# Attention kernel on eight cores: inverse norms once per unit with clip and Newton step on GpSimd, an unswapped sine product, a root's square on ScalarE, and a new written order on every engine

### What does this kernel compute?

```python
qkv = h @ wqkv
q, k, v = split, 8 heads of 64
q = q / clip(norm(q, axis=-1), 1e-12) * q_scale          # the same for k
q = q * cos * scale + rotate_half(q) * sin * scale       # rotate_half: (-x2, x1)
k = k * cos / scale + rotate_half(k) * sin / scale
o = softmax over a window of up to 65 keys of (8 q k) @ v
x = x + o @ wo
h = shift_token(x)
h = (h - mean) / sqrt(var + 1e-5) * ln_g + ln_b
a, g = split(h @ w1 + b1)
x = x + (a * gelu(g)) @ w2 + b2
```

### What does the change do?

- qk_clip, qk_na, qk_nb and qk_nc act once per unit on both tiles (32 values a row), on POOL; qk_ln and qk_r once per unit on ACT. A new ACT step qk_r2 squares the root with a factor (a half of the square), so that the Newton step is one product, one addition of a constant and one product.
- rot_w is one instruction of 1024 elements with no swap; the swap of halves is in the add (rot), in how it reads the sine product.
- c_r2 on ACT squares the feed-forward's root; c_nb is gone.
- In SP's queue the first sequence's rows come first and winT third; cTs goes to ACT's queue ahead of wmods.
- The ORDER of every engine is new. Steps by engine, before and after: on ACT pT 27 and 23, kT 14 and 11, qT 12 and 11, oT 6 and 7, c_hi 0 and 3, b_h 3 and 2, qk_ln and qk_r 16 and 8 each, qk_r2 0 and 8, c_r2 0 and 8; on DVE pT 5 and 9, kT 2 and 5, qT 4 and 5, oT 10 and 9, c_hi 8 and 5, c_lo 4 and 3, h_lo 4 and 6, b_h 1 and 2, rot 4 and 7, s_norm 5 and 1, q_unit 1 and 2, wq_lo 2 and 1, c_nb 8 and 0; on POOL rot 12 and 9, s_norm 11 and 15, q_unit 15 and 14, h_lo 4 and 2, c_lo 4 and 5, wq_lo 0 and 1. Table loads are 19 in both. PE has the same steps, other banks, and 75 idle products ahead of steps instead of 60.

```diff
 "tensor": before, from q_proj1.7, and after
-        pT_mm10.4@0 pT_mm11.4@6 s_mm0.5@1 oT_mm0.4@0 s_mm1.5@5 q_proj0.7@3 oT_mm1.4@0 q_proj1.7@1 qT_mm1.6@0 wo_mm.4@7
-        qT_mm0.6@5 kT_mm1.6@6 kT_mm0.6@7 c_mean.4@0 pT_mm00.5@5 v_proj1.6@3 pT_mm01.5@6 c_var.4@7 pT_mm11.5@5
-        pT_mm10.5@4 s_mm0.6@1 oT_mm0.5@4 oT_mm1.5@3 qT_mm0.7@4 s_mm1.6@5 kT_mm0.7@3 wo_mm.5@4 s_mm0.7@2 pT_mm00.6@7
+        pT_mm10.4@6 pT_mm11.4@1 kT_mm0.5@3 c_down.3@7 s_mm0.5@2 s_mm1.5@6 oT_mm0.4@1 oT_mm1.4@0 q_proj0.7@4
+        q_proj1.7@1 wo_mm.4@0 v_proj0.6@3 pT_mm01.5@6 qT_mm0.6@7 v_proj1.6@4 kT_mm1.6@0 pT_mm00.5@7 c_mean.4@3
+        kT_mm0.6@6 pT_mm10.5@5 pT_mm11.5@7 qT_mm1.6@0 c_var.4@6 s_mm0.6@4 oT_mm1.5@7 oT_mm0.5@0 s_mm1.6@2 qT_mm0.7@0
+        v_proj1.7@6 kT_mm0.7@7 wo_mm.5@1 s_mm0.7@4 kT_mm1.7@1 qT_mm1.7@2 pT_mm00.6@3 pT_mm01.6@6 s_mm1.7@1 pT_mm11.6@3
...
 "vector": after, unit 7's projections
+        q_unit1.6 rot_u0.7 rot_w0.7 qk_ss0.7 s_rec1.5 x_attn.4 qk_ss1.7 rot_u1.7 rot_w1.7 v_sb1.6 rot1.7 s_max0.6
...
 "gpsimd": after, its end
+        qk_nc.6 k_unit0.6 s_norm0.5 q_unit0.6 k_unit1.6 s_norm1.5 qk_clip.7 rot0.7 qk_na.7 qk_nb.7 qk_nc.7 q_unit0.7
+        k_unit0.7 q_unit1.7 k_unit1.7 s_norm0.6 s_norm1.6 c_lo.4 s_norm0.7 s_norm1.7 c_lo.6""",
...
-            sp.dma_start(cTs[:], cT).then_inc(sig["c_in"], 16)
             sp.dma_start(x_row[:, 0], x[0]).then_inc(sig["row_in0"], 16)
             sp.dma_start(idf[:], ident).then_inc(sig["ident_in"], 16)
+            sp.dma_start(winT[:], w_inT).then_inc(sig["win_in"], 16)
...
+            act.dma_start(cTs[:], cT).then_inc(sig["c_in"], 16)
             act.dma_start(wmods[:, 0:2 * D], wmod[:, 0:2 * D]).then_inc(sig["wmod_in"], 16)
-            act.dma_start(winT[:], w_inT).then_inc(sig["win_in"], 16)
...
+            def norm_ln(u):
+                act.wait_ge(sig["qk_newton"], 4 * u + 1)
+                f(lnss[:], ss[:], ACT.Ln, scale=float(2 ** NORM_SHIFT)).then_inc(sig["qk_ln"], 1)
+            def norm_square(u):
+                act.wait_ge(sig["qk_r"], u + 1)
+                if u >= 1:
+                    act.wait_ge(sig["qk_newton"], 4 * u)
+                f(nwt[:], rn[:, u % 2], ACT.Square, scale=HALF_ROOT).then_inc(sig["qk_r2"], 1)
...
+            def c_root_square(u):
+                b = u % SEQS
+                act.wait_ge(sig["c_rstd"], u + 1)
+                f(cnwt[:, b, :], crstd[:, b, :], ACT.Square).then_inc(sig["c_r2"], 1)
...
-                for half in range(2):
-                    a, b = slice(32 * half, 32 * half + 32), slice(32 - 32 * half, 64 - 32 * half)
-                    last = v.tensor_tensor(both(qk_w[:, t, :])[:, :, :, a],
-                                           two(f"q_proj{t}", u).rearrange("p j (h d) -> p j h d", h=HEADS)[:, :, :, b],
-                                           rot[:, u // SEQS, t, 2:4, a].unsqueeze(2).broadcast_to([128, 2, HEADS, 32]), ALU.mult)
-                last.then_inc(sig[f"rot_w{t}"], 1)
+                v.tensor_tensor(both(qk_w[:, t, :]), two(f"q_proj{t}", u).rearrange("p j (h d) -> p j h d", h=HEADS),
+                                rot[:, u // SEQS, t, 2:4, :].unsqueeze(2).broadcast_to([128, 2, HEADS, DH]), ALU.mult)\
+                    .then_inc(sig[f"rot_w{t}"], 1)
...
-                dve.wait_ge(sig[f"qk_newton{t}"], 4 * u + 4)
+                dve.wait_ge(sig["qk_newton"], 4 * u + 4)
...
+            def clip(u):
+                pool.wait_ge(sig["qk_ss0"], u + 1)
+                pool.wait_ge(sig["qk_ss1"], u + 1)
+                g.tensor_scalar(ss[:], ss[:], 1e-24, None, ALU.max).then_inc(sig["qk_newton"], 1)
+            def newton_a(u):
+                pool.wait_ge(sig["qk_r2"], u + 1)
+                g.tensor_tensor(nwt[:], ss[:], nwt[:], ALU.mult).then_inc(sig["qk_newton"], 1)
+            def newton_b(u):
+                pool.wait_ge(sig["qk_newton"], 4 * u + 2)
+                g.tensor_scalar(nwt[:], nwt[:], -1.5, None, ALU.add).then_inc(sig["qk_newton"], 1)
+            def newton_c(u):
+                pool.wait_ge(sig["qk_newton"], 4 * u + 3)
+                g.tensor_tensor(rn[:, u % 2], nwt[:], rn[:, u % 2], ALU.mult).then_inc(sig["qk_newton"], 1)
...
-                g.tensor_tensor(qk_u[:, u % 2, t, :], qk_u[:, u % 2, t, :], qk_w[:, t, :], ALU.add).then_inc(sig[f"rot{t}"], 1)
+                g.tensor_tensor(halved(qk_u[:, u % 2, t, :]), halved(qk_u[:, u % 2, t, :]), halved(qk_w[:, t, :])[:, :, ::-1, :],
+                                ALU.add).then_inc(sig[f"rot{t}"], 1)
```

More of the change, by code:

```diff
@@ L62 @@
[L62 to L71, removed]
@@ L132 @@
[L132 to L138 removed]
+        b_tanh.0 b_gate.0 b_tanh.1 b_dt.0 b_decay.0 b_tanh.2 b_dt.1 b_decay.1 b_xs.0 b_dt.2 b_gate.1 b_decay.2
@@ new lines @@
+    "gpsimd": """
+        b_xh.0 b_xh.1 b_xh.2 rot_set.0 rot_set.1 b_xh.3 rot0.0 qk_clip.0 qk_na.0 qk_nb.0 qk_nc.0 k_unit1.0 q_unit1.0
+        k_unit0.0 q_unit0.0 qk_clip.1 rot0.1 qk_na.1 qk_nb.1 qk_nc.1 rot1.1 s_norm1.0 k_unit1.1 q_unit0.1 q_unit1.1
+        s_norm0.0 qk_clip.2 rot0.2 qk_na.2 qk_nb.2 qk_nc.2 k_unit1.2 q_unit0.2 k_unit0.2 q_unit1.2 s_norm0.1 s_norm1.1
+        qk_clip.3 qk_na.3 qk_nb.3 qk_nc.3 q_unit1.3 q_unit0.3 s_norm1.2 wq_lo.1 c_lo.1 s_norm0.3 s_norm1.3 qk_clip.4
+        rot1.4 qk_na.4 qk_nb.4 c_lo.2 qk_nc.4 k_unit0.4 q_unit0.4 q_unit1.4 k_unit1.4 rot1.5 qk_clip.5 rot0.5 qk_na.5
+        qk_nb.5 qk_nc.5 h_lo.6 q_unit0.5 c_lo.3 s_norm0.4 s_norm1.4 k_unit0.5 qk_clip.6 rot1.6 qk_na.6 h_lo.7 qk_nb.6
+        qk_nc.6 k_unit0.6 s_norm0.5 q_unit0.6 k_unit1.6 s_norm1.5 qk_clip.7 rot0.7 qk_na.7 qk_nb.7 qk_nc.7 q_unit0.7
+        k_unit0.7 q_unit1.7 k_unit1.7 s_norm0.6 s_norm1.6 c_lo.4 s_norm0.7 s_norm1.7 c_lo.6""",
@@ L181, in banks @@
         bank, _, idle = place.partition("+")
+        idle, _, spare = idle.partition("~")
         idle_products[name, int(unit)] = int(idle or 0)
-        unused = [b for b in range(8) if b not in last]
-        idle_bank[name, int(unit)] = (unused[0], None) if unused else (next(iter(last)), last[next(iter(last))])
+        idle_bank[name, int(unit)] = (int(spare or 0), last.get(int(spare or 0)))
         mine = [int(bank) + k for k in range(2 if name in TWO_BANKS else 1)]
@@ L720, in b_layers_input, with norm_exp @@
                 last.then_inc(sig["b_hB"], 1)
-            def norm_ln(u, t):
-                act.wait_ge(sig[f"qk_newton{t}"], 4 * u + 1)
-                f(lnss[:, t, :], ss[:, t, :], ACT.Ln, scale=float(2 ** NORM_SHIFT)).then_inc(sig[f"qk_ln{t}"], 1)
-            def norm_exp(u, t):
-                act.wait_ge(sig[f"qk_ln{t}"], u + 1)
+            def norm_ln(u):
[6 more added lines that the diff above has]
+                f(nwt[:], rn[:, u % 2], ACT.Square, scale=HALF_ROOT).then_inc(sig["qk_r2"], 1)
+            def norm_exp(u):
+                act.wait_ge(sig["qk_ln"], u + 1)
                 if u >= 2:
-                    act.wait_ge(sig[f"q_unit{t}"], u - 1)
-                    act.wait_ge(sig[f"k_unit{t}"], u - 1)
-                f(rn[:, u % 2, t, :], lnss[:, t, :], ACT.Exp, scale=-0.5, bias=biases[:, 1:2]).then_inc(sig[f"qk_r{t}"], 1)
+                    for t in range(TILES):
+                        act.wait_ge(sig[f"q_unit{t}"], u - 1)
+                        act.wait_ge(sig[f"k_unit{t}"], u - 1)
+                f(rn[:, u % 2], lnss[:], ACT.Exp, scale=-0.5, bias=biases[:, 1:2]).then_inc(sig["qk_r"], 1)
             def q_copy(u, t):
@@ L1296, in b_residual_h @@
                 g.tensor_tensor(x1, x1, scan_work(u)["rstd"], ALU.add).then_inc(sig["b_xh"], 1)
-            step = {"rot_set": rotation_tables, "b_xh": b_residual_h, "wq_lo": wq_low, "h_lo": h_low, "c_lo": c_low}
+            step = {"qk_clip": clip, "qk_na": newton_a, "qk_nb": newton_b, "qk_nc": newton_c, "rot_set": rotation_tables, "b_xh": b_residual_h, "wq_lo": wq_low, "h_lo": h_low, "c_lo": c_low}
             for t in range(TILES):
```

182 lines of the change are left out of this document (78 added, 104 removed).

### What did one profiled run look like?

One profiled execution on the slowest core, in us unless ns is written; L12 is line 12 of the kernel. 1 busy time (PEld: TensorE's weight loads), 2 busy tenths in 40 slices (PEclk: granted clock), 3 DMA queues, 4 the chain that ended last, 5 costly groups with the idle time before them and its releaser, 6 DMA issues. The chain is left out here.

```text
span 205.5 us, 5617 instructions; the slowest of 8 cores (204.0 to 205.5 us)
## 1 busy us (share of the span) xinstructions
PE 189.7 (92%) x1940; PEld 144.8 (70%) x1940; DVE 183.0 (89%) x394; ACT 173.5 (84%) x512; POOL 92.3 (45%) x79
## 2 busy tenths in 40 slices
PE   7797899889599999899999999999997999999992
PEld 5464577657488778596786787777776877877771
DVE  1878889999997989999979999999999999776795
ACT  5598999999958997999799599999896999797930
POOL 1010078279951579371084196598298633000010
PEclk9999999999959999999999999999999999999999
DMA  5997310200100002000000220020000200200011
GB/s 110 203 297 290 99 59 0 51 3 18 33 3 5 2 2 54 0 3 0 5 0 3 53 51 3 3 53 0 3 0 5 56 0 0 54 3 0 3 51 51
DMA packets 4908, 8.37 MB, mean 41 GB/s; under 512 B 1041, under 2 KB 2706, under 8 KB 4882
## 3 DMA queue, kind: packets, MB, share of 16 engines
q1 hardware_dynamic: 4594, 7.76, 14.1%
q10 hardware_dynamic: 288, 0.26, 0.6%
HBM read 5.40 MB, written 0.52 MB: 29 GB/s over the span
## 5 line engine op out<-in xcount | busy, mean ns | idle before, releaser
L754 ACT ACTIVATE prob<-ps,nmax 128x128 f32<-128x128 f32 x128 | 45.3, 404 | 2.7 <-DVE nmax L1080 2.7
L1284 POOL TENSOR_TENSOR qk_u<-qk_u,rn 128x512 f32<-128x512 f32 x27 | 29.5, 1115 | 20.5 <-DVE rn L1066 20.5
L754 ACT ACTIVATION_READ_ACCUMULATOR prob<-ps,nmax 128x1 f32 x128 | 31.2, 244 | 0.0
L1276 POOL TENSOR_TENSOR qk_u<-qk_u,qk_w 128x1024 f32<-128x1024 f32 x12 | 28.9, 2414 | 3.1 <-DVE qk_w L1118 3.1
L1288 POOL TENSOR_TENSOR prob<-prob,lrec 128x1024 f32<-128x1024 f32 x11 | 21.2, 1926 | 7.5 <-DVE lrec L1087 7.5
L1080 DVE TENSOR_REDUCE nmax<-ps 128x8 f32<-128x1024 f32 x16 | 19.5, 1220 | 2.8 <-PE ps L511 2.8
L479 PE MATMUL ps<-idf,qk_u 128*128 128x128 f32 x128 | 19.8, 291 | 1.0 <-POOL qk_u L1284 0.6
L1118 DVE TENSOR_TENSOR qk_w<-ps,rot 128x512 f32<-128x512 f32 x32 | 20.3, 675 | 0.0
L1048 DVE TENSOR_REDUCE ss<-qk_sq 128x16 f32<-128x1024 f32 x16 | 19.4, 1210 | 0.6 <-ACT qk_sq L700 0.6
L520 PE MATMUL ps<-idf,prob 128*128 128x128 f32 x128 | 19.2, 283 | 0.7 <-ACT prob L754 0.7
L1106 DVE TENSOR_TENSOR qk_u<-ps,rot 128x1024 f32<-128x1024 f32 x16 | 19.4, 1214 | 0.5 <-ACT qk_sq L700 0.5
(11 more groups left out here) (153 smaller groups left out, 523.4 us busy)
## 6 DMA issues: line engine op xcount, KB each, us to landing
V<-V SPq DMA_DIRECT2D x16, 128.0 KB, 2.3
wq<-in_wqkv SPq DMA_DIRECT2D x2, 768.0 KB, 7.4
w1s<-in_w SPq DMA_DIRECT2D x2, 341.0 KB, 9.6
x_row<-in_x SPq DMA_DIRECT2D x4, 128.0 KB, 3.6
X<-in_xT SPq DMA_DIRECT2D x1, 512.0 KB, 7.0
wos<-in_wo SPq DMA_DIRECT2D x1, 512.0 KB, 8.1
outT<-X SPq DMA_DIRECT2D x4, 128.0 KB, 1.8
w2s<-in_w SPq DMA_DIRECT2D x1, 384.0 KB, 8.4
```

What stands on the lines that cost most here:

```text
L754: last = f(prob[:, t, h, :], ps[:, bank_of[f"s_mm{t}", u] + h // 4, o], ACT.Exp, bias=nmax[:, t, h:h + 1], accum_out=lsum[:, t, h:h + 1])
L1276: g.tensor_tensor(qk_u[:, u % 2, t, :], qk_u[:, u % 2, t, :], qk_w[:, t, :], ALU.add).then_inc(sig[f"rot{t}"], 1)
L1284: g.tensor_tensor(x, x, r, ALU.mult).then_inc(sig[f"{'qk'[which]}_unit{t}"], 1)
```

### How long did it take before?

| | us |
|---|---|
| median of 3 runs (lowest, highest) | 206.82 (206.79, 207.56) |
| the profiled execution | 207.72 |
| its span, first to last instruction, slowest core | 205.5 |
| spans of its eight cores | 204.0 to 205.5 |
| busy PE, PEld, DVE | 189.7, 144.8, 183.0 |
| busy ACT, POOL | 173.5, 92.3 |

### What happened to the run time?

The edit saved 2.7% of the run time.

The changed kernel takes 201.57 us (median of 4 runs, 201.26 to 201.91) against 207.19 for the kernel before beside it (206.79 to 207.60, 4 runs). The ratio is 0.9726, with a 95% interval of 0.9701 to 0.9750: 5.6 us less, where 5.0 was forecast. The ratios leave disturbed executions out; where a kernel's median and its ratio disagree, the ratio counts.

What follows compares the result with a forecast made beforehand. DVE, with ACT close behind, was taken to bind before 159.5 us (the cut), PE after it. Window -6.0, idle products +0.3, loads -0.3, later products +1.0 make -5.0, from 206.82 to 201.8 us; range 198.3 to 207.6.

Steps and rivals of the forecast that it cites:

- What binds: From the first projection at 25.6 to 159.5 us DVE binds (95.1% busy), ACT close behind (89.6%); afterwards PE.
- The gain of the window: Stretch from first projection to 159.5 us: DVE and ACT keep their 92.4% mean share, window 127.9 us, gain 6.0.
- rival 1: ACT binds ahead of 159.5 us and stays 89.6% full; window gains only 1.9 us, total 205.9; chance 0.16.
- The stalls: DVE's clips (4.3 us) and last Newton instructions (1.7) wait on POOL's long ones; 6.0 us of DVE's time goes.
- rival 2: DVE's 6.0 us of collisions with POOL return on longer instructions; window gains 2.8 us, total 205.0; chance 0.14.
- DVE, ACT, POOL: Whole-run busy time by engine: DVE -13.1 us, ACT -1.5, POOL +10, to 102.
- the small instructions at 0.25 us: POOL's 32 new instructions on 32 values, taken at 0.25 us each, 8.0 in all.
- The reversed add: POOL's add reading swapped blocks of 32: taken at no extra cost, 2.41 us; upper bound 27 more for nine.
- The start: Head with its loads: -0.3 us, bounds -0.9 and +0.4; a first projection later than 25.6 would break it.
- the one for the idle products: 15 more idle products on PE, almost all ahead of 25.6 us: +0.3 us, bounds nothing and 1.8.
- What gets later: Behind 159.5 us, unit 7's norm and unit products on POOL reach PE later: +1.0 us, bounds 0 and 4.
- rival 3: Norm's round trip through POOL delays PE, 1.8 us a unit, 14.6 over eight; at 45%, 208.4; chance 0.18.

Runs made afterwards that it cites:

- after_sine_in_halves: Changed kernel with the sine product issued in two instructions again; 201.73 us, ratio 0.9719.
- before_bare_root: Kernel before with the norm's clip and Newton step left out (64 DVE instructions); 202.36 us, ratio 0.9761.
- before_no_clip: Kernel before with only the norm's 16 clips left out; 205.75 us, ratio 0.9926.
- after_wmods_first: Changed kernel with the two loads of ACT's queue swapped, wmods first and cTs second; 201.99 us, ratio 0.9732.
- after_old_loads: Changed kernel with the loads ordered as before: cTs first on SP's queue, wmods and winT on ACT's; 202.09 us, ratio 0.9758.
- after_22_idle: Changed kernel with 22 instead of 16 idle products ahead of the first modulation product; 200.44 us, ratio 0.9653.
- after_bare_root: Changed kernel with the norm's clip, square of the root and Newton step left out (32 POOL instructions, 8 ACT); 200.76 us, ratio 0.9679.

### Why was the prediction right, and where it was not?

**What binds.** It took DVE as the bound ahead of the cut, and the runs bear it out: without the norm's correction DVE lost 8.8 us of its 183.0, and the body 4.7, and the same work put back on it in the changed kernel cost 14 us, 12.7 of it at full clock. What they don't separate is DVE's load from the norm's earlier arrival. In the changed kernel DVE no longer binds one for one (`after_sine_in_halves`).

**The gain of the window.** -6.0 was forecast, and -6.0 found between cores granted the full clock (132.3 to 132.4 before, 126.3 to 126.4 after); four cores at 0.99 before show -6.4 to -6.5, and the profiled core 4 -7.5, of which 1.5 goes with its own clock. The prediction counted no gain from the clock, which is right for the change. But it took its shares from core 4, so the window that it names, 127.9 us, is 1.5 too long: part of the agreement is luck. The loads were 118.0 for DVE and 118.3 for ACT in the forecast, 118.61 and 119.58 in the trace. The mean share of the two is 94.3% instead of 92.4: ACT went to 94.6%, so ACT's old share (rival 1, 205.9) was no limit. Core 3's mean before was 93.3%, so at full clock the mean rose by one point. The assumption that both engines together keep a mean was a guess: it came near because loads that were set 0.6 and 1.3 us too low met a share that was set too low as well. That PE's share would rise to 97.5% is not in it.

**The stalls.** 6.0 us was to go. All stalls of DVE went from 7.8 to 2.0 us, and two of the seven adds (0.82 and 0.49 us over) took up a little, as rival 2 had it; its full 205.0 would have needed all. As a mechanism that rival is real: 4.9 us stay when all the small instructions leave the old order (`before_bare_root`), 5.5 us on seven cores and 7.2 on one when only the clips go (`before_no_clip`). That so few were left in the new order was not derived by the prediction.

**DVE, ACT, POOL.** DVE lost 12.8 us (forecast 13.1). ACT lost 0.4 instead of 1.5. POOL gained 14.3 instead of 10: here a term was mis-sized, the small instructions at 0.25 us. They average 0.39, above the 0.35 that the text had set as a sign of a wrong forecast, since single ones stretch to 1.15 and 1.30 us (below); undisturbed they take what was assumed. The sum also left out a fifth `c_lo` on POOL; that group has 1.7 us more. The reversed add costs nothing, as taken.

**The start.** This step missed. -0.3 for the loads and +0.3 for the idle products were to make the head even, and the mean of the cores is even, 25.92 both times. But the time is the slowest core's, and that core starts 0.75 us later: at 27.55, well behind the 25.6 that the text had set as the sign. On core 7 DVE had the first rows early (at 3.14; core 1 before 4.28, core 4 5.13) and then waited 2.2 us for the modulation product, for which PE had waited 0.36 us for `wmods`. The place of `wmods` doesn't explain the late cores, since they stay when it comes first (`after_wmods_first`, `after_old_loads`); the new loads are worth perhaps 0.7 us by the latter. The term that failed is the one for the idle products: the prediction counted the 15 that were added as a cost of 0.3 us and did not see that the runs of them around the modulation product got shorter. Six more there take 1.5 us off the kernel (`after_22_idle`).

**What gets later.** This step missed too, to the good side: +1.0 was charged and the stretch behind the cut lost 0.3 to 0.4 us instead. POOL's products were ready when PE came to them. The round trip that the charge and rival 3 rest on costs 1.0 us in the body, all units together, and all of it ahead of the cut (the window is 125.4 in `after_bare_root`). In rival 3's sum, eight times 1.8 is 14.4, not 14.6, which moves its 208.4 by 0.1.

In sum, on the slowest cores, -6.5 in the window (some 0.5 of it clock), +0.75 in the head and -0.3 behind the cut against -6.0, 0 and +1.0. The misses nearly cancel, and that the total came so close is luck.

### What carries over to other kernels?

Tiny instructions on a busy engine cost more than their sum here where another engine's long one had just been released: look at the means of equal small instructions, and at the longest of them. Before moving such a chain to an idle engine, ask for how long its consumers can wait, since both its place and its length count; here 1.0 us in all was the price, and 1.2 us more per unit cost 3.2. On a kernel with eight cores, split span and head core by core: the body of the changed kernel agreed to 0.1 us on all cores and told edits apart that the run times could not. And look at what an edit does on all eight: the slowest core of `before_no_clip` shows a stall that seven others don't have.
